# Two-layer gated block with routed experts: router logits carried beside the attention output, a new order of the first stage, four row buffers, and an earlier tile table

### Which function is being tuned?

```python
# 64 sequences of 64 tokens, D = 128, 16 heads of 8, 8 experts with FF = 512, two experts per token
x = x + tanh(g_xattn[0]) * xattn0(layernorm(x), ctx)
x = x + tanh(g_ffn[0])   * ffn0(layernorm(x))
x = x + tanh(g_xattn[1]) * xattn1(layernorm(x), ctx, mask)
x = x + tanh(g_ffn[1])   * ffn1(layernorm(x))

def layernorm(x): return (x - mean(x)) / sqrt(var(x) + 1e-5)

def xattn0(x_q, x_kv):                       # pooled ("additive") attention
    queries = x_q @ Wq + bq
    q_w = softmax((queries @ Wqa + bqa) * scale, over tokens); pooled_q = sum(q_w * q_heads)
    keys = x_kv @ Wk + bk
    k_w = softmax((keys * pooled_q @ Wka + bka) * scale, over tokens); pooled_k = sum(k_w * k_heads)
    kv = ((x_kv @ Wv + bv) * pooled_k) @ Wt + bt
    return (kv + queries) @ Wp + bp

def ffn0(x):                                 # ffn1: gelu, no biases, chunks of equal size per expert
    logits = x @ W_router + b_router
    top_vals, top_idx = top_k(logits, 2); w = softmax(top_vals)
    return sum over the two experts e of w[e] * (relu(x @ W1[e] + b1[e]) @ W2[e] + b2[e])

def xattn1(q_in, mem, mask):                 # usual softmax attention in 16 heads
    return merge(softmax(mask(q @ k.T / sqrt(8))) @ v) @ Wo.T
```

### What was edited?

The router's logits are no longer computed from transposed normalised rows. The first stage centres the router's weights, folds them with the attention's output weights, and the attention's output projection gives 8 (or 16) more columns; they are kept as columns 128 to 135 of `X` and scaled by the norm's `rstd`. The rows carry the token's weight as well (260 halves in place of 258), the expert loop scales its result by it, and the combine only adds. Layer 0 has four row buffers; the table comes between `rows 3` and the last two `keyparts`. In layer 1 the router's steps are at earlier places of the loop.

```diff
-ROW16 = 2 * D + 2
+ROW16 = 2 * D + 4
-        X = sb("X", [P, NT, D])
+        X = sb("X", [P, NT, D + E])
+        wox = sb("wox", [P, D + E])
+        def pack_of(l, c):
+            return (pack_more if l == 0 and c % 4 >= 2 else pack)[:, c % 2, :, :, :]
+        def pack_ahead(l):
+            return 4 if l == 0 else 2
         ORDER = [s_.split() for s_ in (
-            "load 0/load 1/load 2/load 3/logits 0 0/load 4/weights 0 0/load 5/pool 0 0/split 0/load 6/load 7/heads 0 0/"
-            "logits 0 1/split 1/keys 0/weights 0 1/split 2/pool 0 1/logits 1 0/split 3/weights 1 0/split 4/pool 1 0/"
-            "heads 0 1/split 5/keys 1/split 6/heads 1 0/logits 1 1/values 0/scale 0/attend 0/add 0/values 1/split 7/"
-            "weights 1 1/scale 1/pool 1 1/route 0/attend 1/choose 0/heads 1 1/add 1/rows 0/values 2/scale 2/attend 2/"
-            "values 3/route 1/add 2/choose 1/scale 3/attend 3/rows 1/route 2/add 3/choose 2/keyparts 0/rows 2/route 3/"
-            "keyparts 1/choose 3/keyparts 2/rows 3/keyparts 3").split("/")]
+            "load 0/load 1/fold 0/load 2/fold 1/load 3/logits 0 0/load 4/weights 0 0/load 5/pool 0 0/split 0/load 6/load 7/"
+            "heads 0 0/logits 0 1/split 1/keys 0/weights 0 1/split 2/pool 0 1/logits 1 0/weights 1 0/split 3/pool 1 0/"
+            "heads 0 1/keys 1/split 4/heads 1 0/logits 1 1/values 0/scale 0/attend 0/add 0/values 1/split 5/weights 1 1/"
+            "scale 1/pool 1 1/route 0/attend 1/choose 0/heads 1 1/values 2/add 1/rows 0/scale 2/attend 2/split 6/route 1/"
+            "choose 1/values 3/add 2/rows 1/scale 3/attend 3/split 7/route 2/choose 2/add 3/rows 2/keyparts 0/route 3/"
+            "choose 3/keyparts 1/rows 3/table 0/keyparts 2/keyparts 3").split("/")]
...
-            for step in range(NT + 19):
+            for step in range(NT + 16):
...
-                p_, rest = divmod(step - 19, 2 * CT_TILES)
+                p_, rest = divmod(step - 16, 2 * CT_TILES)
...
+            for c in range(NC // 2):
+                keys_stored(c)
 
             sp.wait_ge(table, 1)
...
+            for c in range(NC // 2, NC):
+                keys_stored(c)
+            for u in range(2):
+                sp.wait_ge(qk_out[u], PART_STORES * (NC // 2))
...
+            def fold_transposed():
+                pe.wait_ge(fold_in, 3)
+                for i, w in enumerate((wtp[:, 0:D], wqp[:, 0:D], crow, wo1T)):
+                    ins = t.transpose(PS[:, 4, i * D:(i + 1) * D], w, ident[:])
+                ins.then_inc(fold_ps, 1)
+
+            def fold_router():
+                pe.wait_ge(gates, 2)
+                for i, l in enumerate((0, 0, 0, 1)):
+                    ins = mm(PS[:, 4, i * E:(i + 1) * E], foldT[:, i, :], wrc[:, l, :])
+                ins.then_inc(fold_ps, 1)
...
                 for s in range(CT_TILES):
-                    o = PS[:, A_BANK[c], s * D:(s + 1) * D]
+                    o = attended_ps(c)[:, s // 2, s % 2, :]
                     T = c * CT_TILES + s
                     mm(o, uT[:, c % 2, s * P:(s + 1) * P], wtp, stop=False)
                     ins = mm(o, xnT[:, T * P:(T + 1) * P], wqp, start=False)
                 ins.then_inc(att_ps, 1)
-
-            def route_transposed(l, c):
...
-            def route_logits(l, c):
...
                 pe.wait_ge(x3t_sb, c + 1)
+                for s in range(CT_TILES):
+                    T = c * CT_TILES + s
+                    mm(PS[:, 7, T * E:(T + 1) * E], xnT1[:, c % 2, s * P:(s + 1) * P], wrc[:, 1, :])
                 mm(PS[:, BANK_Q[c % 2], :], wq1T, xnT1[:, c % 2, :]).then_inc(qk_ps, 1)
...
-                mm(PS[:, 6, 0:D], oT[:, T % 2, :], wo1T).then_inc(o_ps, 1)
+                mm(PS[:, 6, 0:DE], oT[:, T % 2, :], wox[:]).then_inc(o_ps, 1)
...
             def route_high(l, c):
                 act.wait_ge(rt[l]["xn"], c + 1)
-                if c >= 2:
-                    act.wait_ge(scat[l][c % 2], 16 * CT_TILES * TOPK * (c // 2))
-                a.activation(pack[:, c % 2, :, 0, 0:D], XN[:, slots(l, c), :], ACT.Copy).then_inc(pack_hi, 1)
+                if c >= pack_ahead(l):
+                    act.wait_ge(scat[l][c % pack_ahead(l)], 16 * CT_TILES * TOPK * (c // pack_ahead(l)))
+                a.activation(pack_of(l, c)[:, :, 0, 0:D], XN[:, slots(l, c), :], ACT.Copy).then_inc(pack_hi, 1)
...
             def residual(c):
                 dve.wait_ge(att_ps, c + 1)
                 dve.wait_ge(x_plus, c + 1)
-                x = X[:, tiles(c), :].rearrange("p s d -> p (s d)")
-                tt(x, x, PS[:, A_BANK[c], :], ALU.add).then_inc(x1_done, 1)
+                x, xl, o = by_bank(X[:, tiles(c), :]), X[:, tiles(c), D:DE], attended_ps(c)
+                tt(by_bank(lpart[:]), o[:, :, :, DE:DEE], by_bank(bc(std[:, tiles(c)], 2, E)), ALU.mult)
+                tt(x, x, o[:, :, :, 0:DE], ALU.add).then_inc(x1_done, 1)
                 dve.wait_ge(x1_done, c + 1)
+                link(tt(xl, xl, lpart[:], ALU.add))
...
+            def route_lg(l, p):
+                t = pair(p)
+                link(tt(lg[:, t, :], X[:, t, D:DE], bc(rstd[:, t], 2, E), ALU.mult))
                 if l == 0:
...
+                    link(tt(lg[:, t, :], lg[:, t, :], bc(brb[:], 1, 2 * CT_TILES), ALU.add))
...
-                        ins = tt(yrow[:, q, :, :], y, bc(b2b[:, ds(e * D, D)], 1, 2), ALU.add)
-                    else:
-                        ins = v_.tensor_copy(yrow[:, q, :, :], y)
+                        tt(yrow[:, q, :, :], y, bc(b2b[:, ds(e * D, D)], 1, 2), ALU.add).then_inc(f["biased"][0], 1)
+                        dve.wait_ge(f["biased"][0], i * XS_LEAD + q + 1)
+                        y = yrow[:, q, :, :]
+                    for u in range(2):
+                        w = xin[:, q, u, :].bitcast(F32)[:, D + 1:D + 2]
+                        ins = v_.tensor_scalar(yrow[:, q, u, :], y[:, u, :], w, None, ALU.mult)
...
-                for k in range(TOPK):
-                    for s in range(CT_TILES):
-                        T = c * CT_TILES + s
-                        ins = v_.scalar_tensor_tensor(out=X[:, T, :], in0=yc[:, slot, s, k, :],
-                                                      scalar=wgt[:, T, k:k + 1], in1=X[:, T, :],
-                                                      op0=ALU.mult, op1=ALU.add)
-                    if k == 0:
-                        link(ins)
-                ins.then_inc(x_ff[l], 1)
+                x = X[:, tiles(c), 0:D]
+                link(tt(x, x, yc[:, slot, :, 0, :], ALU.add))
+                tt(x, x, yc[:, slot, :, 1, :], ALU.add).then_inc(x_ff[l], 1)
```

More of the change, by code:

```diff
@@ L73, in sem @@
             return ctx.enter_context(nc.semaphore(name))
-        xs = [nc.dram_tensor(f"xs{l}", [XS_ROWS, ROW16], F16).ap() for l in range(2)]
+        xs = [nc.dram_tensor(f"xs{l}", [XS_ROWS, ROW16 // 2], U32).ap() for l in range(2)]
         ys = [nc.dram_tensor(f"ys{l}", [Y_ROWS, D], F32).ap() for l in range(2)]
@@ L90, in build @@
         wr = sb("wr", [P, 2, E])
+        wrc = sb("wrc", [P, 2, E])
+        wox = sb("wox", [P, D + E])
         bcol = sb("bcol", [P, 4])
@@ L116, in build @@
         rstd = sb("rstd", [P, NT])
+        std = sb("std", [P, NT])
+        lpart = sb("lpart", [P, CT_TILES, E])
         nwt = sb("nwt", [P, 2, 2 * CT_TILES])
@@ L140, in build @@
         onesE = sb("onesE", [P, E])
[L142 removed]
+        big1 = sb("big1", [P, 80, E])
         row_f = sb("row_f", [P, 80])
@@ L195, in build @@
         wqqa = at(81.25, [32])
-        wtp = at(82, [D])
-        wqp = at(82.5, [D])
+        wtp = at(108, [D + 2 * E])
+        wqp = at(108.5625, [D + 2 * E])
+        foldT = at(85.5, [4, D])
+        centre = at(89.5, [D])
+        crow_lg = at(82, [E])
         crow = at(83, [D])
@@ L254, in build @@
         dve_step = sem("dve_step")
-        fold_ps, fold_sb = sem("fold_ps"), sem("fold_sb")
+        fold_ps = sem("fold_ps")
         xn_done = sem("xn_done")
@@ L265, in build @@
         fold_in = sem("fold_in")
-        rt = [{k: sem(f"r{l}_{k}") for k in ("xn", "xT", "xT_sb", "logits", "lg", "mask", "rank",
-                                             "rank_read", "ranked", "count", "packed")} for l in range(2)]
+        rt = [{k: sem(f"r{l}_{k}") for k in ("xn", "mask", "rank", "rank_read", "ranked", "count", "packed")}
+              for l in range(2)]
         table, gap, gap_exp = (sem(f"r_{k}") for k in ("table", "gap", "exp"))
         x_plus = sem("x_plus")
-        scat = [[sem(f"scat{l}_{u}") for u in range(2)] for l in range(2)]
+        scat = [[sem(f"scat{l}_{u}") for u in range((4, 2)[l])] for l in range(2)]
         tails = sem("tails")
@@ L363, in build, with attended_ps, by_bank @@
         LEAD = 6
-        G0, G1 = -LEAD - 2, NT + 13
-        BANK_XT, BANK_LG, BANK_RANK = ((2, 3), (7, 7)), (6, 7), (6, 7)
+        G0, G1 = -LEAD - 2, NT + 10
+        BANK_RANK = (6, 7)
         BANK_Q, BANK_K = (2, 5), (4, 5)
-        LG0, RANK0, TOTAL0 = 256, 320, 384
+        RANK0, TOTAL0 = 320, 384
```

(160 more changed lines are left out.)

71 lines of the change are left out of this document (33 added, 38 removed).

### What did one profiled run look like?

One profiled execution on the slowest core, in us unless ns is written; L12 is line 12 of the kernel. 1 busy time (PEld: TensorE's weight loads), 2 busy tenths in 40 slices (PEclk: granted clock), 3 DMA queues, 4 the chain that ended last, 5 costly groups with the idle time before them and its releaser, 6 DMA issues.

```text
span 911.7 us, 16560 instructions
## 1 busy us (share of the span) xinstructions
PE 541.2 (59%) x4929; PEld 447.9 (49%) x4930; DVE 435.5 (48%) x1456; ACT 287.4 (32%) x459; POOL 389.5 (43%) x437
## 2 busy tenths in 40 slices
PE   2588677126139999971343475755554302999960
PEld 2266466113029999960112364654444201999960
DVE  4774556452402222228853478677685520122217
ACT  1220011112114444433740475655462100323310
POOL 5112006354606666663000253436566662566650
PEclk9675867555559999995665587855655555999985
DMA  7999999722422222212424543332104112332218
GB/s 203 246 148 181 155 147 148 112 62 80 118 80 79 81 73 75 80 47 94 126 82 146 137 130 90 92 94 55 43 19 128 44 46 64 78 80 75 79 39 275
DMA packets 108272, 94.16 MB, mean 103 GB/s; under 512 B 11904, under 2 KB 96640, under 8 KB 108144
## 3 DMA queue, kind: packets, MB, share of 16 engines
q1 hardware_dynamic: 94144, 69.71, 36.9%
q0 software_dynamic: 9840, 21.53, 8.6%
q10 hardware_dynamic: 4224, 2.10, 0.8%
HBM read 46.07 MB, written 47.22 MB: 102 GB/s over the span
## 4 chain that ended last, share of the span: by engine, by line
PE 44%; DVE 22%; DMA 9%; issue 8%; POOL 7%; ACT 5%; SPq 4%; ACTq 0%; POOLq 0%; DVEq 0%
PE PS L663 39%; POOL xs L439 6%; DVE X L1523 3%; DVE work L1188 3%; DMA xs<-pack,adr_i 2%; DVE XN L1209 2%; PE PS L833 2%; DVE stats L1193 2%; DMA q_parts<-w1l 1%; ACT work L1097 1%; DVE work L1576 1%; PE PS L944 1%; DVE rtmp L1188 1%; SPq L577 1%; DMA k_parts<-work 1%
## 5 line engine op out<-in xcount | busy, mean ns | idle before, releaser
L439 POOL DMA_INDIRECT xs<-pack,adr_i x128 | 125.6, 981 | 124.1 <-ACT pack L1030 88.8
L449 POOL DMA_INDIRECT ys<-work x144 | 140.4, 975 | 35.1 <-issue 35.1
L663 PE MATMUL PS<-work 128*128 128x36 f16 (+6 forms) x1376 | 105.9, 254 | 79.5 <-DVE work L1188 57.5
L663 PE MATMUL PS<-w,work 128*128 x1152 | 142.7, 277 | 3.0 <-issue 1.5
L476 POOL TENSOR_TENSOR work<-XN,work 128x1024 f16<-128x1024 f32 x32 | 68.2, 2130 | 166.2 <-ACT work L1128 166.0
L663 PEld LDWEIGHTS PS<-w,work 128*128 128x128 f32 x1152 | 134.1, 192 | 8.1 <-issue 6.2
L663 PEld LDWEIGHTS PS<-work 128*128 128x128 f16 (+3 forms) x1376 | 82.4, 134 | 101.4 <-issue 82.8
L1188 DVE TENSOR_TENSOR work<-PS,work 128x128 f32<-128x128 f32 (+4 forms) x130 | 51.1, 414 | 165.6 <-issue 67.3
L663 PE MATMUL PS<-work,w1h 128*128 128x256 f16 x576 | 101.7, 279 | 0.6 <-issue 0.6
L1081 ACT ACTIVATE work<-PS,b 128x256 f32<-128x256 f32 x160 | 62.6, 474 | 100.2 <-PE PS L663 97.7
L663 PE MATMUL PS<-work,w1l 128*128 128x256 f16 x288 | 80.1, 278 | 0.0
(11 more groups left out here) (210 smaller groups left out, 856.2 us busy)
## 6 DMA issues: line engine op xcount, KB each, us to landing
xs<-zrow SPq DMA_DIRECT2D x8, 2193.0 KB, 41.9
work<-xs SPq DMA_DIRECT2D x144, 64.5 KB
work<-ys SPq DMA_DIRECT2D x16, 512.0 KB, 4.2
k_parts<-work SPq DMA_DIRECT2D x24, 128.0 KB
q_parts<-w1l SPq DMA_DIRECT2D x24, 128.0 KB
w<-k_parts SPq DMA_DIRECT2D x8, 384.0 KB
work<-q_parts SPq DMA_DIRECT2D x8, 384.0 KB
work<-k_parts SPq DMA_DIRECT2D x32, 96.0 KB
```

The costliest lines, as they stand in the source:

```text
L439: g.indirect_dma_start(xs[l], bass.IndirectOffsetOnAxis(adr_i[:, k, T:T + 1], 0), pack[:, c % 2, s, k, :], None).then_inc(scat[l][c % 2], 16)
L449: g.indirect_dma_start(ys[l], bass.IndirectOffsetOnAxis(xin[:, q, u, :].bitcast(U32)[:, D:D + 1], 0), yrow[:, q, u, :], None).then_inc(ff[ ...
L663: return t.matmul(o, lhsT, rhs, start=start, stop=stop, skip_group_check=True)
```

### How long did it take before?

| what | value |
| --- | --- |
| time, median of 3 | 913.0 us (910.97 to 916.11) |
| profiled execution | 913.45 us, span 911.7 us |
| busy: PE, DVE, POOL, ACT | 541.2, 435.5, 389.5, 287.4 us |
| granted TensorE clock, mean | 0.734 |
| first scatter of layer 0's rows | 138.75 us |
| busy in 300 to 350 us (experts of layer 0): PE, DVE | 49.03, 11.52 us |
| step from one expert tile to the next there | 3.32 us |
| last pair of layer 1: its norm's statistics begin; its first scatter | 703.99 us; 726.83 us |
| final combines: first begins | 891.04 us |

### What was expected?

POOL's row scatters, standing between chunk pairs for buffer refills, were taken to pace the first routing stage, with a chain of keys, table and tails ending it. Terms: 17 + 8 + 9 + 8 - 3 = 39, so 874 us, range 857 to 892.

### Did it help?

Change in run time: -3.7%.

The changed kernel takes 878.11 us, median of 8 runs (875.77 to 881.39), against 911.48 us (910.97 to 916.11) before, now over 8 runs too: a ratio of 0.9627, 95% interval 0.9606 to 0.9649, or 33 us less. The profiled execution has a span of 874.2 us, against 911.7 before, at a mean granted clock of 0.749 (0.734 before).

A forecast was written before the change was run, and what follows sets the result against it.

The forecast's parts named there:

- the 17 us of the first stage: First routing stage: four row buffers and the table ahead of the last keys start the loads near 241, not 258.74; 17 us saved.
- the stores of layer 1's key parts, and no longer the scatters, end the first stage last: End of first stage: 64 scatters end at about 222 us, key stores later, with loads starting near 241.
- it was to take 34 us to the first tile loads: After the table, SyncE: tails about 10, then two chunks of keys twice, 3 + 8.7 each; about 34 us in all.
- VectorE should reach the end of the table near 207: First stage: VectorE finishes the table of expert tiles near 207 us, before SyncE's remaining tails and key stores.
- 3 taken off again for a slower start: Start: more weights to load, a fold with four transposes and a copy, attention matmuls of 144 columns for 128; costs 3 us.
- The early table: First stage: table built ahead of the last keys; counted with the four buffers in the 17 us, no size of its own.
- 4 us in layer 0 and 4 at the end: Combines: 128 operations become 32 wider ones without scaling, mostly hidden behind loads of ys; 4 us each place, 8 in all.
- 8 us for TensorE's dropped work: Layer 1 attention: transposes, copies and logit matmuls fall out of the router; about 8 us saved from PE.
- 9 for the scatters' earlier start: Layer 1: last two pairs' 32 scatters start earlier, run back to back for 41 us, land some 9 us before 748.7.
- The strongest way to a slower kernel: Expert loops: semaphore step and two scalings per tile, exposed on half of 136 tiles, cost 41 us; 915 us; slower: 0.02.

### Why the prediction came close, and which of its steps failed

**The main cause is the two further row buffers of layer 0.** The prediction counted them in the 17 us of the first stage, with an earlier table of expert tiles, and was right about how they work. POOL scatters a row group per 1.27 us. With two buffers ScalarE could refill them only after the scatters had landed, and POOL then stood for 13.1, 7.2 and 11.9 us between the pairs of chunks. TensorE, VectorE and ScalarE, which work one list of steps, stood behind the same refill: of the 11 us from 158 to 169 they were busy for 1.47, 0.76 and 0.80. Put back to two buffers, the changed kernel took 903.9 us instead of 878.1, and its first expert tile came at 259.3 us instead of 233.9. Four buffers alone, in the kernel before, brought 911.9 us (the median on that chip) down to 892.1, 20 of the 33 us. How long a refill takes differs from stretch to stretch: the last scatter of the first pair, the sixteenth in a row, landed after 10.75 us, in a stretch where the large stores that zero layer 1's rows in DRAM were under way (155 GB/s from 158 to 169 us); the last one of layer 1, again the sixteenth in a row, landed after 2.29 us, with 47 GB/s from 704 to 749 us. That the zeroing stores are the reason is likely and not shown: no run moved them. The Trainium skill (DMA: Bandwidth & Descriptors, Anatomy of one DMA) puts the fixed cost of a transfer issued from GpSimd at about 2.0 us; the 2.29 agrees, the 10.75 does not, and for a stretch like that one the measurement decides.

**That the stores of layer 1's key parts, and no longer the scatters, end the first stage last** was forecast and is so: the last scatter is issued at 213.9 us, the last key store lands at 227.6, and the tile loads begin then. From the end of the table of expert tiles it was to take 34 us to the first tile loads; it took 32 (195.4 to 227.6).

**"VectorE should reach the end of the table near 207" was the step that failed most.** It got there at 195.4. So the first stage, where 17 us were forecast and 3 taken off again for a slower start, gained 30.8. Two things were mis-sized. The start was to cost 3 us for the weights' fold and wider matmuls, and the first scatter instead came 6 earlier, at 132.75 for 138.75 us. And VectorE, for whose 207 no working was given, runs nearly without a gap through routing once it waits for neither buffers nor transposes: from 130 to 195 us it was busy for 56.9 us, before for 31.8, and with four buffers in the kernel before for 41.9. There the table was ready only at 223.8 us, behind the last key stores, and ahead of these stood the last pair's transposes and logit matmuls. The buffers alone brought the first expert tile 21.2 us forward, the rest of the change without them 5.4, both together 30.8. So the new order and the shorter router, which no run took apart, pay about 10 us where the buffers have opened the way. With two buffers and the table behind the last key parts as before, the first tile is only 3.6 us earlier than before.

**The early table, counted in the same 17 us, is worth nothing.** With the table put behind the last key parts again, the kernel took 878.4 us for 878.1. The stores of padding rows (tails) and the key stores come one behind the other on SyncE either way.

**The combines, which add each token's two expert results to `X` and no longer scale them, were to give 4 us in layer 0 and 4 at the end.** In layer 0 the stretch from the last result to the first scores grew by 5.0 us. Its cause was in the diff and missing from the sum: four matmuls of 8 columns each, ahead of every chunk's query projection, stretched that step from 2.09 to 3.79 us, and this is on the chain for chunk after chunk. Without them this stretch was 7.8 us shorter and the kernel took 867.3 us, 10.8 less (13 by the ratios to the kernel before, 7.4 between the profiled executions). At the end 2.6 us were gained, since the loads of `ys` (7.00 and 7.89 us in the chain) now hold that stretch. The adds themselves did become cheap: four tiles' two results took eight operations and 2.20 us, and take two and 1.39. The Trainium skill (Perfetto Trace Analysis, Optimizing Scalar/DVE Operations) puts an overhead of about 60 ns on every VectorE instruction that works on SBUF and says that grouping into larger operations can help a saturated engine. These numbers point the same way, though the operation changed too, as the scaling left it.

**In layer 1 two gains were added that are one.** I counted 8 us for TensorE's dropped work and 9 for the scatters' earlier start. The stage ends with 32 scatters nearly in a row, so whatever is saved ahead of them shows only as their earlier start: from the first scores to the first of these 32 it took 188.5 us for 197.6, and the whole was 9.4. TensorE's busy time in this stretch fell by 16 us (126.8 to 111.0), twice the 8 forecast, and still the stretch shortened by no more than 9.4. I then took the router's earlier place in the loop for its cause, and that fell too: three steps later, as before, the kernel took 875.8 us and this stretch grew by 2.1. What is left as the likely cause, the dropped transposes, copies and logit matmuls between a pair's norm and its scatters, was not run by itself, so it stays open.

**The strongest way to a slower kernel, that the expert loops pay for the scaling, did not come.** The 72 tiles of layer 0 with their last stores took 145.9 us for 145.2, the 64 of layer 1 117.0 for 117.0. One tile still follows another after 3.32 us, TensorE's time.

So 39 us were forecast, and 33 measured by the medians, 37.5 between the two profiled executions. That the total came so close is in part luck, for the errors cancel in these: 17 too few in the first stage (14 for 30.8), 9 too many in layer 0's middle (4 for -5.0), 8 too many in layer 1 (17 for 9.4), 1 too many at the end.

### What carries over to other kernels?

Where one engine fills a few buffers that another empties by slow transfers, look at how long the transfers take to land in that very stretch, and at who stands in program order behind the refill: here 8 KB a partition of further buffers, alone, took 20 us off, and the rest of the change without them about 10. When work is taken off one place by adding small operations in another, price the small ones where they stand; four matmuls of 8 columns on a chain cost 1.7 us a chunk. Savings ahead of one serial queue are not added up: only the queue's start counts.

### What was not expected of the hardware?

Four fp32 matmuls of 128x8, each with its own 128x128 weights, lengthened their step by 1.7 us, 0.43 us each, against 2.1 us for the 128x512 fp32 projection beside them: a sixty-fourth of the columns for a fifth of the time. The granted clock was 0.50 from 399 to 404 us, the lower level of 1.2 GHz, and 0.58 in the mean from 384 to 450 us. For these matmuls the number of columns was no guide to the price.

The last two waits for stored key parts, each for 128 KB stores, took from 5.6 to 9.8 us in the chains of these kernels, so a difference of 3 us worked out from one of these durations did not show.
